# Two loads of x moved from GpSimd's DMA queue to SyncE's

### What does this kernel compute?

```python
F = inputs.shape[1]
idx_i, idx_j = np.triu_indices(F, k=1)
vi = inputs[:, idx_i, :]
vj = inputs[:, idx_j, :]
vidots = jnp.einsum('bpd,pde->bpe', vi, W)
return vidots * vj
```

### Which lines change?

Pairs 3 and 5 are issued by SyncE, into the queue of the stores. Each load stands right behind the store that holds the last fill of the tile whose place it takes (stores 15 and 31), and has no wait of its own: the store's wait covers it. They signal a semaphore of their own. GpSimd's queue keeps the four cut pairs and the words. Rows, bytes, buffers and packets of the loads are the same.

```diff
@@ -76,10 +76,12 @@
 assert all(PLACE["turn", t, X_PARTS[0]] == t * TILE_FILLS for t in range(TILES + 1))
 
 
-def x_rows(pair):
-
-    cuts = (0, X_CUT, ROWS) if pair in PARTED else (0, ROWS)
-    return list(zip(cuts, cuts[1:]))
+CUT_ROWS = ((0, X_CUT), (X_CUT, ROWS))
+
+
+def last_store_of(tile):
+
+    return ((tile + 1) * FILLS - 1) // CHUNK_FILLS
 
 
 assert X_BUFS == 2 * X_BATCH and TILES % X_BATCH == 0
@@ -138,7 +140,9 @@
             return ctx.enter_context(nc.semaphore(name))
 
         x_loaded = [sem(f"x_loaded{b}") for b in range(X_BUFS)]
+
         pair_loaded = [sem(f"pair_loaded{b}") for b in range(X_BUFS // X_BATCH)]
+        whole_loaded = sem("whole_loaded")
         words_loaded = [sem(f"words_loaded{n}") for n in range(len(CUTS))]
         x_head_loaded = sem("x_head_loaded")
         w_loaded = [sem(f"w_loaded{g}") for g in range(len(W_GROUPS) - 1)]
@@ -191,6 +195,12 @@
                 load_x(tile)
             for n in range(STORES):
                 store(n)
+                for pair in range(X_BUFS // X_BATCH, TILES // X_BATCH):
+
+                    if pair not in PARTED and n == last_store_of(X_BATCH * pair - X_BUFS + X_BATCH - 1):
+                        buf = X_BATCH * pair % X_BUFS
+                        sp.dma_start(x_sb[:, buf:buf + X_BATCH, 0:F * D],
+                                     x_rows_of[:, X_BATCH * pair:X_BATCH * (pair + 1), :]).then_inc(whole_loaded, 16)
             for r in range(RING):
                 sp.wait_ge(stored[r], 16 * len(range(r, STORES, RING)))
 
@@ -279,8 +289,12 @@
                             act.wait_ge(x_loaded[tile], 16)
                         elif tile < TILES and tile % X_BATCH == 0:
                             pair = tile // X_BATCH
-                            dmas = sum(len(x_rows(p)) for p in range(2 + pair % 2, pair + 1, 2))
-                            act.wait_ge(pair_loaded[pair % 2], 16 * dmas)
+                            if pair in PARTED:
+                                before = [p for p in PARTED if p <= pair and p % 2 == pair % 2]
+                                act.wait_ge(pair_loaded[pair % 2], 16 * len(CUT_ROWS) * len(before))
+                            else:
+                                before = [p for p in range(X_BUFS // X_BATCH, pair + 1) if p not in PARTED]
+                                act.wait_ge(whole_loaded, 16 * len(before))
                         act.sem_inc(x_ready, 1)
                     wait_for_fill(act, n)
                     if tile == TILES:
@@ -324,18 +338,17 @@
 
             shifts = 0
             load_words(CUTS[shifts], shifts)
-            for tile in range(X_BUFS, TILES, X_BATCH):
-
-                by_vector = PLACE["products", tile - X_BUFS + X_BATCH - 1, FILLS - 1]
+            for pair in PARTED:
+
+                by_vector = PLACE["products", X_BATCH * pair - X_BUFS + X_BATCH - 1, FILLS - 1]
                 pool.wait_ge(freed[by_vector % SLOTS], by_vector // SLOTS + 1)
-                buf = tile % X_BUFS
-                for lo, hi in x_rows(tile // X_BATCH):
+                buf = X_BATCH * pair % X_BUFS
+                for lo, hi in CUT_ROWS:
                     nc.gpsimd.dma_start(x_sb[lo:hi, buf:buf + X_BATCH, 0:F * D],
-                                        x_rows_of[lo:hi, tile:tile + X_BATCH, :]).then_inc(
+                                        x_rows_of[lo:hi, X_BATCH * pair:X_BATCH * (pair + 1), :]).then_inc(
                                             pair_loaded[buf // X_BATCH], 16)
-                if tile // X_BATCH in PARTED:
-                    shifts += 1
-                    load_words(CUTS[shifts], shifts)
+                shifts += 1
+                load_words(CUTS[shifts], shifts)
             load_words(CUTS[shifts + 1], shifts + 1)
             for n in range(len(CUTS)):
                 pool.wait_ge(words_loaded[n], 16)
```

### What did one profiled run look like?

One profiled execution on the slowest core, in us unless ns is written; L12 is line 12 of the kernel. 1 busy time (PEld: TensorE's weight loads), 2 busy tenths in 40 slices (PEclk: granted clock), 3 DMA queues, 4 the chain that ended last, 5 costly groups with the idle time before them and its releaser, 6 DMA issues.

```text
span 671.9 us, 7778 instructions
## 1 busy us (share of the span) xinstructions
PE 580.1 (86%) x3144; PEld 320.0 (48%) x3144; DVE 596.8 (89%) x976; ACT 98.2 (15%) x97; POOL 10.9 (2%) x22
## 2 busy tenths in 40 slices
PE   5989997999969999799987989979998899999950
PEld 3544554545426454354544445444454545445430
DVE  2979997999969999799997999979998899999970
ACT  2111110111102111110111102011110111111000
POOL 0000010000000001000000001000010000000000
PEclk9999998899999999999998999989997899999995
DMA  9999999999999999999999999999999999999996
GB/s 367 423 435 428 423 430 426 439 429 428 434 428 432 435 437 413 424 436 434 431 413 438 434 431 427 416 435 430 429 421 425 430 425 429 437 435 434 429 435 291
DMA packets 12831, 285.14 MB, mean 424 GB/s; under 512 B 1680, under 2 KB 1680, under 8 KB 2192
## 3 DMA queue, kind: packets, MB, share of 16 engines
q1 hardware_dynamic: 10800, 272.37, 94.9%
q0 software_dynamic: 2016, 12.59, 4.5%
HBM read 24.91 MB, written 260.05 MB: 424 GB/s over the span
## 4 chain that ended last, share of the span: by engine, by line
DMA 52%; DVE 42%; PE 2%; issue 1%; ACT 0%; DVEq 0%
DMA y<-ring 51%; DVE ring L311 42%; PE psum L217 1%; PE psum L202 1%; DMA x_sb<-x 1%; ACT x_t L294 0%; ACT x_t L293 0%; ACT x_t L292 0%; DVEq L266 0%; DVEq L115 0%
## 5 line engine op out<-in xcount | busy, mean ns | idle before, releaser
L311 DVE TENSOR_TENSOR ring<-psum,x_sb 128x1024 f32<-128x1024 f32 (+15 forms) x976 | 596.8, 693 | 55.2 <-DMA y<-ring 41.2
L217 PE MATMUL psum<-w_sb,x_t 64*128 64x512 f32 (+7 forms) x2880 | 541.9, 497 | 55.4 <-DVE ring L311 39.9
L217 PEld LDWEIGHTS psum<-w_sb,x_t 64*128 64x128 f32 x2880 | 289.2, 190 | 288.2 <-DVE ring L311 221.6
L292 ACT COPY x_t<-psum 128x1024 f32<-128x1024 f32 x32 | 32.4, 1014 | 520.1 <-PE psum L202 520.1
L202 PE MATMUL psum<-ident,x_sb 128*128 128x128 f32 x264 | 39.0, 295 | 12.6 <-DVE ring L311 5.4
L202 PEld LDWEIGHTS psum<-ident,x_sb 128*128 128x128 f32 x264 | 30.8, 150 | 39.8 <-issue 29.1
L293 ACT COPY x_t<-psum 64x1024 f32<-64x1024 f32 x32 | 32.3, 1010 | 0.4
L294 ACT COPY x_t<-psum 64x1024 f32<-64x1024 f32 x32 | 32.2, 1005 | 0.4
L333 POOL DMA_DIRECT2D x_sb<-x x10 | 6.7, 675 | 485.4 <-DVE ring L311 485.4
L323 POOL DMA_DIRECT2D words<-x x6 | 3.5, 588 | 0.3 <-issue 0.3
L292 ACT ACT_TABLE_LOAD x1 | 1.3, 1283 | 0.9 <-PEq L354 0.9
## 6 DMA issues: line engine op xcount, KB each, us to landing
y<-ring SPq DMA_DIRECT2D x62, 4096.0 KB, 20.4
x_sb<-x POOLq DMA_DIRECT2D x4, 1920.0 KB, 29.7
w_sb<-w SPq DMA_DIRECT2D x4, 1024.0 KB, 11.6
x_sb<-x POOLq DMA_DIRECT2D x2, 2048.0 KB, 29.6
x_sb<-x SPq DMA_DIRECT2D x3, 1024.0 KB, 25.0
w_sb<-w SPq DMA_DIRECT2D x2, 1280.0 KB, 18.5
w_sb<-w SPq DMA_DIRECT2D x1, 768.0 KB, 6.7
x_sb<-x SPq DMA_DIRECT2D x1, 544.0 KB, 3.6
```

What stands on the lines that cost most here:

```text
L217: product = nc.tensor.matmul(in_psum(slot, lo, hi), x_t[rows, entry(LEFT[lo], h), :], w_sb[rows, col:col + (hi - lo) * D], start=True, sto ...
L292: nc.scalar.copy(x_t[:, same, :], turned)
L311: last = nc.vector.tensor_tensor(in_ring(place + lo % FILL, hi - lo), in_psum(n % SLOTS, lo, hi), right_factors(tile, lo, hi), ALU.mult)
```

### How fast was the old version?

| | |
|---|---|
| time, median of 3 runs | 673.67 us (673.24 to 673.84) |
| time of the profiled execution | 673.71 us |
| its span in the profile | 671.9 us |
| busy: VectorE / TensorE / ScalarE / GpSimd | 596.8 / 580.1 / 98.2 / 10.9 us |
| moved by DMA | 285.14 MB, of it 24.91 MB read and 260.05 MB written in HBM |
| mean rate of the DMA over the span | 424 GB/s |
| share of the 16 DMA engines' time, SyncE's queue / GpSimd's queue | 94.9% / 4.5% |

### What was predicted before the run?

The prediction took the DMA engines to bound the kernel where the change acts, with bytes unchanged. Moving the loads saved 0.25 us and ended queue sharing of at most 0.14 us a load, giving 673.4 us, range 671.8 to 675.0.

### Faster or slower?

About level: a run takes 0.27% more time than it did.

| | before | after |
|---|---|---|
| time, median of 12 runs each | 673.75 us (673.12 to 674.31) | 675.55 us (674.78 to 676.56) |
| span of the profiled execution | 671.9 us | 674.7 us |
| VectorE busy / TensorE busy | 596.8 / 580.1 us | 597.1 / 580.1 us |

The ratio is 1.0027 (95% interval 1.0018 to 1.0036): slower, by 1.80 us. The profiled execution of after took 676.56 us, the slowest of its twelve, so its span shows a little more than the typical loss. In the kernel after the second load, pair 5, stands behind store 30, which holds the last fill of tile 7, and not behind store 31.

The account below looks back on a forecast made before the run.

Parts of the forecast that it names:

- DMA bounds the kernel, and the bytes stay the same.: Windows before and during the loads of pairs 3 and 5: DMA share 1.00, so time is bytes over rate.
- The two loads cost 10.1 us in GpSimd's queue and 9.8 us in SyncE's, so 0.25 us are saved.: Moved loads, 4.19 MB: priced at each queue's average rate, 0.25 us less in all, within the rounding of the shares.
- Sharing the engines between two queues costs at most 0.14 us a load.: Windows with a load under way: 430 GB/s against 432 without, so sharing costs at most 0.14 us for each load.
- VectorE waits longer once and has more work queued, and the load lands in time.: Store behind each load: held up about 5 us once; load lands 25 to 30 us after issue, so nobody waits.
- The engines' shares at the end stay equal.: End of the run: DMA engines' shares stay equal, if a 128-row load gives each the same rows in either queue.
- The strongest way to the other side: SyncE's queue: write-read switches idle engines about a microsecond each, 2 us or more, 675.7 us; slower by over 0.2%: 0.18.

### Why was the prediction wrong?

The main cause of the measured outcome, 675.55 instead of 673.75 us, is that the two loads stand in the same DMA queue as the stores. With the same two loads in ScalarE's queue the kernel took 673.51 us, against 673.50 for the kernel before, and with them in GpSimd's queue at the later moment 673.82 us. How the queue turns into time is read from one trace of each kernel: in the stores' queue the reads of x took 366 ns for 8 KB on average, in the other two 310 ns, and one DMA engine in sixteen, which was already the last, ended 2.8 us later, while the mean end of all sixteen stayed where it was.

**"DMA bounds the kernel, and the bytes stay the same."** Right as far as it goes. The DMA share was 1.00 or 1.01 in the 40 us windows before and during the loads in both kernels. But time as bytes over a mean rate holds for the mean engine, and the kernel ends with the last one.

**"The two loads cost 10.1 us in GpSimd's queue and 9.8 us in SyncE's, so 0.25 us are saved."** This step failed, as the price of the reads and as a price for the mean engine. The 9.8 us came from a queue's average rate, and that average is one of stores, 260 MB of its 272 MB. A read of x behind stores in that queue is another thing: 512 reads at 366.4 ns on 16 engines are 11.7 us, where the prediction had 9.8 and 309.7 ns a read would make 9.9 us, so the term was 1.9 us too small. The rate tells the same: 384 GB/s over 14 us against 432 before, where the first load passes. That this is about the loss proves nothing, though: the packets of the stores took 1.8 us less per engine in the same trace, and all packets together 668.2 us per engine in both kernels. For the mean engine the change was as free as predicted. What the sum had no term for is the delay of the last engine.

**"Sharing the engines between two queues costs at most 0.14 us a load."** Read rightly from the rates, but too low for one load at least: from 342 to 385 us in the clock of the packet records, 9.8 us ahead of the page's, where pair 5 passed in GpSimd's queue, the stores' packets took 0.70 us per engine over 1,213 ns each, against 0.08 us from 385 to 425 us. And the prediction saw in this only a cost to be saved, and not that the reads stay short where the packets take turns. Where they take turns with stores, in GpSimd's or in ScalarE's queue, 1,536 and 512 reads held nine and four that took over 330 ns; in the store queue 89 of 512 did.

**"VectorE waits longer once and has more work queued, and the load lands in time."** Right. VectorE's longest wait for a store grew from 3.7 to 6.2 us and its waits in all from 41.2 to 43.4 us, while the DMA share stayed at 1.00. The load landed 24.8 us after its issue, and no engine waited for it. Issuing the loads at the later moment but from GpSimd's queue gave 673.82 us, so the moment itself costs nothing that can be measured.

**"The engines' shares at the end stay equal."** This is where the prediction failed in its time. The bytes stayed equal, the ends did not. One engine needs some 9.97 us for its part of a store where most others need 9.68. In the profiled executions it ended at 681.3 us before and 684.1 us after, while the mean of all sixteen was 677.9 and 677.8. The first engine lost 0.85 and 0.7 us in the two loads, the last one 1.2 us each time. The others ended 1.1 us or more ahead of the last one before the change, and in these traces the later stores were less disturbed (over all engines 32 KB packets of 1,219 ns on average against 1,222). The slow engine was 1.65 us behind its course of before by store 33, after both loads, and 2.8 us at the end; what added the rest is not known. The sum of the durations of all packets is the same in both traces, 668.2 us per engine: a total hides this, the last engine shows it.

**The strongest way to the other side** was named as engines idle for about a microsecond at each change from writes to reads and back, 2 us or more, 675.7 us. The size was nearly that of the outcome, 675.55 us. The manner was not. From 191 to 205 us, where the first load passes, packets covered 99.8% of the sixteen engines' time against 100.4% before (a packet begins a few ns before the one ahead of it ends, hence more than 100), a difference of 0.1 us per engine. And with four times as many changes (each load in four pieces behind four stores) the loss went from 1.8 to 2.6 us (1.5 to 3.3) and not to 7. A microsecond for each change had no row behind it either, so that the size came out is luck. It deserved more than the 0.18 that it was given, as the rows in hand could not exclude it: none of them held a read behind a store in one queue.

What stays open is why such a read is slow. Three explanations fell. It is not that all engines read at once in a long run: pieces of four reads per engine were as slow, 368.9 ns. The start of both kernels says so too, and also that the queue by itself is not enough: there SyncE's queue held only loads, nearly all engines read at once for 19 us, and the 639 reads of 8 KB took 311 ns on average, one of them over 330 ns (642 and 312 ns, none over 330, in the kernel after). Only in the last 5 us before the first store were some slower, 45 of 243 and 11 of 246. It is not the distance of exactly 128 KB between the rows in HBM: with 4 KB of padding behind each row of x the reads took 369.8 ns. It is not the hardware that generates the descriptors: it did so in ScalarE's queue too. And it depends on something else yet: with the same rows cut in 120 and 8, as GpSimd's queue loads them at 309.7 ns, the store queue needed 480.3 ns a read and the kernel 680.07 us. Over all the kernels the excess of the moved reads (what they took over 309 ns each, per engine) and the loss go together (0.0 us with +0.0, 1.1 with +0.7, 1.8 with +1.8, 1.9 with +2.6 and +1.3, 5.5 with +6.6), which is a pattern and no proof that the slow reads carry the loss: with a loss of 1.8 us the mean engine paid nothing, and with one load alone moved the reads were slow and no engine was late in the profiled execution. The step from slow reads to the late engine is argued from these traces, and the physical reason was not found.

### What carries over to other kernels?

In a kernel that is bound by its stores, keep the loads out of the stores' queue. ScalarE's and GpSimd's both served for that here: in them the packets take turns with the stores', and the read of 8 KB kept its 310 ns. When all DMA engines are busy to the end, price a change by the engine that ends last and not by the mean: compare the last few microseconds of both traces, where a DMA share near 0.06 is one engine alone. And do not price one kind of packet by a queue's average rate when the average is made of another kind.

### What did the hardware show unexpectedly?

One of the 16 DMA engines is slower than the others for the same packets: its packets of 32 KB took mostly 1,236 to 1,284 ns against 1,213, and a store some 9.97 us against 9.68 (followed from packet to packet by their starts and ends). It is so in stretches in which GpSimd's queue carries nothing (stores 49 to 59 of the kernel after, 9.95 to 10.09 us each). It ended about when compute did: the last store of all took 9.68 us on it in both kernels, and the one ahead of it 9.69 us before and 10.28 us after, where one packet took 1,481 ns. Whether compute causes it was not tested. The Trainium skill, page DMA: Bandwidth & Descriptors, section Latency and other measured facts, says that DMA engines 7 and 15 are usually slower than the others, with the rings of software-generated descriptors as a guess at the cause. The traces agree that one is slower; they do not tell its number, and the slowness in stretches without packets in GpSimd's queue speaks against that guess as its only cause.

The same section tells of copies between HBM tensors that lose rate at row distances of large powers of two, and of a distance of 4 MiB at which 4 KB of padding gave the rate back; its table has 207 GB/s at 512 KiB against 164 at 2 MiB. Here, in a load to SBUF at a distance of 128 KB, padding changed nothing: 369.8 against 366.4 ns a read.

That packets of two queues take turns on each engine is what the same page says in its section Queues, rings and completion order. The traces agree: a load of 2 MB landed 28.6 to 29.6 us after its issue in another queue than the stores and 24.8 us behind the stores, and its reads were spread between packets of stores in the one case and in a row in the other.
